# Two-layer modulated network: the second layer's attention as a pipeline over chunks, and row rings of eight tiles

## The edit

- Rings of eight: XR goes from 4 to 8 for gathered and result rows of both layers, and the two layers share their semaphores. In layer 0 GpSimd first issues 8 gathers, then in turn four gathers and four scatters.
- The second layer's attention becomes a pipeline in which every chunk goes through all steps, interleaved by hand on each engine. ScalarE weighs the first pick and normalizes rows (scale and bias of one activation). TensorE transposes the normalized rows before the modulation, and ScalarE applies the modulation per partition as it copies the transposed rows out (columns_in, columns_router). The mean square is a matmul by a matrix of 1/128 (ones_c). The residual is a second matmul by diag_g into the same accumulation. GpSimd takes the inverse standard deviations by a power of -0.5, and modulates the rows that are saved for the second experts.
- The preparation of weights (w4_s, wo_g, diag_g, modT) goes ahead of the first experts, and the rescaling of mf_s and phase_s ahead of the attention, behind ScalarE's last work on the first experts' tiles.
- The tail: ScalarE weighs the first pick, GpSimd takes the inverse root, and VectorE does scaling and modulation in one operation.

```diff
-XR = 4
+XR = 8
+BATCHED = 4
 PICKS = 2 * NTILE
-LEAD = 6
...
+XT1, PA, PX, PS, PG, BK1, XT2, SQ1 = range(8)
+SCORE = (SQ1, XT1)
...
-            for j in range(ST0 + LEAD):
-                if j < ST0:
+            for j in range(XR):
+                take_rows(0, j, xl0)
+            for b in range(0, ST0, BATCHED):
+                for j in range(b + XR, min(b + XR + BATCHED, ST0)):
                     take_rows(0, j, xl0)
-                if j >= LEAD:
-                    put_rows(0, j - LEAD, ys0)
+                for j in range(b, b + BATCHED):
+                    put_rows(0, j, ys0)
+
+            def inverse_std(c, moments_done, done):
+
+                pool.wait_ge(S[moments_done], c + 1)
+                nc.gpsimd.tensor_scalar(ln_nmr[:, c, :], ln_mv[:, c, :, 0], -1.0, None, ALU.mult)
+                then(nc.gpsimd.tensor_scalar(ln_rs[:, c, :], ln_mv[:, c, :, 1], LN_EPS, None, ALU.add))
+                then(nc.gpsimd.tensor_tensor(ln_rs[:, c, :], ln_rs[:, c, :], eps_s[:, 3:4].broadcast_to([P, CT]), ALU.pow))
+                nc.gpsimd.tensor_tensor(ln_nmr[:, c, :], ln_nmr[:, c, :], ln_rs[:, c, :], ALU.mult).then_inc(S[done], 1)
+
+            def rows_router(c):
+
+                h = h_tok[:, c * CT:(c + 1) * CT, :]
+                wide = lambda k: mod[:, 1, c // 2, k, :].unsqueeze(1).broadcast_to([P, CT, C])
+                pool.wait_ge(S["t2_ps"], c + 1)
+                then(nc.gpsimd.tensor_tensor(h, h, wide(CB), ALU.mult))
+                nc.gpsimd.tensor_tensor(h, h, wide(SB), ALU.add).then_inc(S["rows1"], 1)
 
             for c in range(NCHUNK):
-                ts = slice(c * CT, (c + 1) * CT)
-                pool.wait_ge(S["xn_ready"], c + 1)
-                pool.wait_ge(S["rms_sum"], c + 1)
...
+            for c in range(NCHUNK):
+                inverse_std(c, "ln2", "rs2")
+                if c:
+                    rows_router(c - 1)
+            rows_router(NCHUNK - 1)
...
+            for c in range(NCHUNK):
+                ss = ssum[:, c * CT:(c + 1) * CT]
+                pool.wait_ge(S["o_sq"], c + 1)
+                then(nc.gpsimd.tensor_scalar(ss, ss, RMS_EPS2, None, ALU.add))
+                nc.gpsimd.tensor_tensor(ss, ss, eps_s[:, 3:4].broadcast_to([P, CT]), ALU.pow).then_inc(S["o_rstd"], 1)
...
             act.wait_ge(S["in_phase"], 16)
             nc.scalar.activation(mf_s[:, :, H1:2 * H1], mf_s[:, :, H1:2 * H1], ACT.Copy, scale=1.0 / (2 * PI)).then_inc(S["phase_done"], 1)
             nc.scalar.activation(phase_s[:, :, :], phase_s[:, :, :], ACT.Identity, bias=eps_s[:, 2:3], scale=1.0 / (2 * PI)).then_inc(S["phase_done"], 1)
+            act.preload_act_table_set(LOG_EXP)
+
+            def weigh_first(l, c, y):
+
+                act.wait_ge(gathered[l, c], 16 * 2)
+                for t in range(c * CT, (c + 1) * CT):
+                    ins = nc.scalar.activation(y[0][:, t, :], y[0][:, t, :], ACT.Copy, scale=wts[:, 0, t:t + 1])
+                ins.then_inc(S["y_scaled"], 1)
+
+            def normed(c, rs_done, done):
+
+                act.wait_ge(S[rs_done], c + 1)
+                for t in range(CT):
+                    ins = nc.scalar.activation(h_tok[:, c * CT + t, :], x_tok[:, c * CT + t, :], ACT.Identity,
+                                               bias=ln_nmr[:, c, t:t + 1], scale=ln_rs[:, c, t:t + 1])
+                ins.then_inc(S[done], 1)
+
+            def columns_in(c):
+
+                b = c // 2
+                act.wait_ge(S["t1_ps"], c + 1)
+                act.wait_ge(S["prep_done"], 1)
+                nc.scalar.activation(chunk_of(hT, c), bank(XT1), ACT.Identity, bias=modT[:, b, 1:2], scale=modT[:, b, 0:1]).then_inc(S["hT1"], 1)
+                if c:
+                    act.wait_ge(S["ss_ps"], c)
+                nc.scalar.activation(sq1[:, :], bank(XT1), ACT.Square, bias=modT[:, b, 1:2], scale=modT[:, b, 0:1]).then_inc(S["sq1"], 1)
+
+            def rms_columns(c):
+
+                act.wait_ge(S["ss_ps"], c + 1)
+                if c >= 2:
+                    act.wait_ge(S["p4_ps"], 4 * (c - 1))
+                then(nc.scalar.activation(xnT[:, c % 2, :], bank(SQ1), ACT.Ln, bias=eps_s[:, 0:1]))
+                nc.scalar.activation(xnT[:, c % 2, :], xnT[:, c % 2, :], ACT.Exp, scale=-0.5).then_inc(S["rms1"], 1)
+
+            def sigmoids(c):
+                cs = slice(c * CHUNK, (c + 1) * CHUNK)
+                act.wait_ge(S["p4_ps"], 4 * c + 2)
+                nc.scalar.activation(sideT[:, cs], bank(PS), ACT.Sigmoid).then_inc(S["p4_side"], 1)
+                act.wait_ge(S["p4_ps"], 4 * c + 3)
+                nc.scalar.activation(aT[:, cs], bank(PA), ACT.Sigmoid, bias=vec[:, V["ba"]]).then_inc(S["p4_a"], 1)
+                act.wait_ge(S["p4_ps"], 4 * c + 4)
+                nc.scalar.activation(gateT[:, cs], bank(PG), ACT.Sigmoid).then_inc(S["p4_gate"], 1)
+
...
+            def normed_in(c):
+                normed(c, "rs1", "xhat1")
+
+            def normed_out(c):
+                normed(c, "rs2", "xhat2")
+
+            weigh_first(0, 0, y0)
+            weigh_first(0, 1, y0)
+            normed_in(0)
+            columns_in(0)
+            weigh_first(0, 2, y0)
+            rms_columns(0)
+            normed_in(1)
+            columns_in(1)
+            weigh_first(0, 3, y0)
+            rms_columns(1)
             act.preload_act_table_set(SIGMOID)
-            for c in range(NCHUNK):
-                sigmoids(c)
+            sigmoids(0)
+            normed_in(2)
+            columns_in(2)
+            sigmoids(1)
             act.preload_act_table_set(LOG_EXP)
-            for c in range(NCHUNK + 2):
-                if c < NCHUNK:
-                    rstd(3, c)
-                if c > 1:
-                    columns_router(c - 2)
+            rms_columns(2)
+            normed_in(3)
+            columns_in(3)
+            normed_out(0)
+            rms_columns(3)
+            act.preload_act_table_set(SIGMOID)
+            columns_router(0)
+            sigmoids(2)
+            normed_out(1)
+            columns_router(1)
+            sigmoids(3)
+            act.preload_act_table_set(LOG_EXP)
+            normed_out(2)
...
+            def squares(c):
+
                 act.wait_ge(S["o_mix"], c + 1)
                 for t in range(c * CT, (c + 1) * CT):
-                    ins = nc.scalar.activation(o1sq[:, t, :], o1[:, t, :], ACT.Square, accum_out=ssum[:, t:t + 1])
-                then(ins)
...
+            def rows_in(c):
+                pe.wait_ge(S["xhat1"], c + 1)
+                if c:
+                    pe.wait_ge(S["sq1"], c)
+                for t in range(CT):
+                    last = nc.tensor.transpose(ps[:, XT1, t * P:(t + 1) * P], h_tok[:, c * CT + t, :], ident)
+                last.then_inc(S["t1_ps"], 1)
+
+            def mean_square(c):
+                pe.wait_ge(S["sq1"], c + 1)
+                if c:
+                    pe.wait_ge(S["xn1"], c)
+                nc.tensor.matmul(bank(SQ1), ones_c[:, :], sq1[:, :], start=True, stop=True).then_inc(S["ss_ps"], 1)
+
             def project_in(c):
 
-                pe.wait_ge(S["hT_sb"], 2 * NCHUNK + (NCHUNK if c % 2 else c + 1))
-                if c >= 2:
-                    pe.wait_ge(S["p4_gate"], c - 1)
-                    pe.wait_ge(S["x_added"], NCHUNK + c - 1)
-                for m, b in enumerate(PROJ[c % 2]):
-                    nc.tensor.matmul(bank(b), w4_s[:, m, :], chunk_of(hT, c), start=True, stop=True).then_inc(S["p4_ps"], 1)
+                pe.wait_ge(S["xn1"], c + 1)
+                for m, b, free in ((1, PX, "b_gated"), (2, PS, "p4_side"), (0, PA, "p4_a"), (3, PG, "p4_gate")):
+                    if c:
+                        pe.wait_ge(S[free], c)
+                    nc.tensor.matmul(bank(b), w4_s[:, m, :], xnT[:, c % 2, :], start=True, stop=True).then_inc(S["p4_ps"], 1)
 
             def project_back(c):
                 pe.wait_ge(S["gated_y"], c + 1)
+                if c:
+                    pe.wait_ge(S["x1_added"], c)
+                h = chunk_of(hT, c)
                 for t in range(CT):
-                    last = nc.tensor.matmul(ps[:, PROJ[c % 2][1], t * P:(t + 1) * P], gateT[:, c * CHUNK + t * P:c * CHUNK + (t + 1) * P],
-                                            wo_g[:, c // 2, :], start=True, stop=True)
-                last.then_inc(S["o_ps"], 1)
-
...
+            def rows_router(c):
+                pe.wait_ge(S["xhat2"], c + 1)
+                if c:
+                    pe.wait_ge(S["hT2"], c)
+                for t in range(CT):
+                    last = nc.tensor.transpose(ps[:, XT2, t * P:(t + 1) * P], h_tok[:, c * CT + t, :], ident)
+                last.then_inc(S["t2_ps"], 1)
+
...
+                pe.wait_ge(S["hT2"], c + 1)
+                pe.wait_ge(S["xn1"], NCHUNK)
+                if c >= 2:
                     pe.wait_ge(S["logit_sb"], NCHUNK + c - 1)
...
+                for t in range(CT):
```

(160 more changed lines are left out.)

190 lines of the change are left out of this document (80 added, 110 removed), and 3 rows, old and new, of the table names.

## The computation

```python
# layer 0, experts: top 2 of 8, hidden 512, relu
x = x + gb * L0_ffn(h)                      # rows gathered by expert, put back by token
# layer 1, attention
h = layernorm(x) * (1 + ca) + sa            # ca, sa, ga: [batch, 128]
norm = sqrt(mean(h * h, -1) + 1e-5)
xn = h * (rms_weight / norm)
A = sigmoid(xn @ w_A + b_A)
x_el = xn @ w_x
sidegate = sigmoid(xn @ w_output)
gate = sigmoid(xn @ w_sidegate)
s_t = A_t * s_{t-1} + (x_el * sidegate)_t   # scan along the sequence
x = x + ga * ((gate * s) @ w_o + h)
# layer 1, experts: top 2 of 16, hidden 256
h = layernorm(x) * (1 + cb) + sb
out = sum over the two picks of weight * (tanh(mag) * cos(softplus(freq) + 0.1 + phase)) @ down
out = out * rsqrt(mean(out * out, -1) + 1e-6) * norm_w
x = x + gb * out
```

## Baseline

| | |
|---|---|
| time before, median of 3 | 830.16 us (828.38 to 835.23) |
| profiled execution, its time and its span | 829.45 us, 827.6 us |
| PE, DVE, ACT, POOL busy | 540.1, 559.5, 306.6, 411.2 us |
| first layer's expert tiles | 375 to 498 us of the span |
| rows of the first experts back on the chip | 505.4 us |
| second layer's attention, up to the last router scores | 505.4 to 600 us |
| routing of the second experts, up to the first gathered row | 600 to 632 us |
| second experts' first and second half | 632 to 716 us, 724 to 797 us |
| rows back, tail, store | 797 to 828 us |

### One profiled run, no edit

How to read it: one execution, slowest core, us unless ns; L and a number is a source line. 1 busy time by engine, 2 the same in 40 slices (tenths; PEclk the granted TensorE clock), 3 DMA queues, 4 the chain that set the end, 5 groups by cost and what they waited for, 6 DMA issues and landing times.

```text
span 827.6 us, 8703 instructions
## 1 busy us (share of the span) xinstructions
PE 540.1 (65%) x1820; PEld 280.6 (34%) x1821; DVE 559.5 (68%) x1091; ACT 306.6 (37%) x616; POOL 411.2 (50%) x291
## 2 busy tenths in 40 slices
PE   3658889679888959418888890056504777377740
PEld 1323333333333324215656560023402222155530
DVE  6765698779599988493223335936794788856547
ACT  3365453364535623002222221372101655690003
POOL 0067879478777958015566651110004666056650
PEclk9869889798978989758999996577555999787875
DMA  5044345123222420361111124000100114311124
GB/s 158 4 155 151 131 138 197 62 79 123 81 77 79 128 76 26 138 282 41 39 44 38 42 41 127 0 1 0 52 0 26 45 37 40 108 35 38 44 68 120
DMA packets 36657, 63.51 MB, mean 77 GB/s; under 512 B 5202, under 2 KB 22164, under 8 KB 36116
## 3 DMA queue, kind: packets, MB, share of 16 engines
q1 hardware_dynamic: 30996, 51.64, 18.4%
q0 software_dynamic: 5632, 11.55, 5.6%
HBM read 53.99 MB, written 9.18 MB: 76 GB/s over the span
## 4 chain that ended last, share of the span: by engine, by line
PE 43%; DVE 29%; issue 9%; ACT 7%; DMA 4%; DVEq 3%; another core or an unknown queue 2%; POOL 1%; SPq 1%; ACTq 0%; POOLq 0%
PE ps L853 12%; PE ps L953 8%; DVE hs L1303 4%; PE ps L938 4%; PE ps L822 4%; PE ps L847 3%; DVE h_tok L1106 3%; PE ps L945 2%; DVEq L1360 2%; DVE prod L1313 2%; DVE p_hot L1194 2%; PE ps L1037 1%; PE ps L1056 1%; DVE freq L1476 1%
## 5 line engine op out<-in xcount | busy, mean ns | idle before, releaser
L428 POOL TENSOR_TENSOR bu<-uT,b_sb 128x1024 f32<-128x1024 f32 x64 | 149.1, 2349 | 33.5 <-DVE uT L1283 33.5
L853 PE MATMUL ps<-prod,cst 128*128 128x512 f32 x256 | 140.3, 698 | 0.5 <-DVE yT L1323 0.3
L396 POOL DMA_INDIRECT y_dram<-ys,rows_i x88 | 87.7, 996 | 88.7 <-DVE ys L1533 37.6
L390 POOL DMA_INDIRECT xl<-h_dram,rows_i x88 | 89.3, 1015 | 49.5 <-issue 23.3
L560 ACT ACTIVATE ps<-dtT,neg_a 128x512 f32<-128x512 f32 x128 | 84.9, 682 | 52.1 <-DVE hs L1303 50.4
L439 POOL TENSOR_TENSOR prod<-hs,c_sb 128x1024 f32<-128x1024 f32 x32 | 75.1, 2348 | 56.4 <-DVE hs L1303 49.1
L1303 DVE TENSOR_TENSOR_SCAN hs<-ps,bu 128x512 f32<-128x512 f32 x64 | 74.1, 1207 | 25.4 <-ACT ps L560 22.7
L853 PEld LDWEIGHTS ps<-prod,cst 128*128 128x128 f32 x256 | 54.0, 222 | 89.8 <-issue 86.4
L1303 DVE TENSOR_TENSOR_SCAN hs<-ps,carry,bu 128x512 f32<-128x512 f32 x64 | 78.1, 1267 | 6.5 <-ACT ps L560 6.0
L847 PE MATMUL ps<-bc_f,sel_f 32*128 32x512 f32 x64 | 43.6, 766 | 50.9 <-DVE prod L1313 50.9
L1037 PE MATMUL ps<-mf_s,xt 128*128 x96 | 55.7, 667 | 19.6 <-ACT xt L629 8.7
(11 more groups left out here) (220 smaller groups left out, 941.4 us busy)
## 6 DMA issues: line engine op xcount, KB each, us to landing
b_sb<-b_rows SPq DMA_DIRECT2D x32, 512.0 KB, 4.5
c_sb<-b_rows SPq DMA_DIRECT2D x32, 256.0 KB, 3.6
w_s<-in_w SPq DMA_DIRECT2D x17, 256.0 KB, 4.1
mf_s<-in_mf SPq DMA_DIRECT2D x1, 4096.0 KB, 17.2
h_dram<-h_tok SPq DMA_DIRECT2D x8, 256.0 KB
b_s<-in_b SPq DMA_DIRECT2D x1, 2048.0 KB, 8.0
phase_s<-in_phase SPq DMA_DIRECT2D x1, 2048.0 KB, 23.0
down_s<-in_down SPq DMA_DIRECT2D x1, 2048.0 KB, 7.7
```

The lines of the kernel that those rows point to most:

```text
L390: pool.indirect_dma_start(xl[:, j % XR, :], None, h_dram[l], bass.IndirectOffsetOnAxis(ap=rows_i[:, 0, j:j + 1], axis=0)).then_inc(loaded[ ...
L396: pool.indirect_dma_start(y_dram[l], bass.IndirectOffsetOnAxis(ap=rows_i[:, 1, j:j + 1], axis=0), ys[:, j % XR, :], None).then_inc(saved[l ...
L428: nc.gpsimd.tensor_tensor(bu[:, g % RING, :, :], uT[:, c % 2, :, :], b_sb[:, k % BRING, g % 2, :].unsqueeze(1).broadcast_to([P, ND, CHUNK] ...
L853: last = nc.tensor.matmul(bank(Y_BANK + d), ident, prod[:, g % RING, d, :], start=n == 0, stop=n == NS - 1)
```

## A guess before measuring

Where changed, the kernel was taken as bound by one engine after another, not throughput. From 830.2 us, attention 25, first experts 14 and tail 3 less gave 788 us, 8 in 10 between 773 and 803.

## Timing with the edit

Change in run time: +0.35%.

The changed kernel takes 835.1 us (median of 42 executions), the kernel before 831.6 us (42 too); the ratio is 1.0035 with a 95% interval from 1.002 to 1.005. Single executions scatter by more than that, from 829.4 to 842.5 us in the changed kernel. The change made the kernel slower by a third of a per cent, where 5% less was forecast.

What follows compares the result with a forecast made beforehand.

Steps and rivals of the forecast that it cites:

- First experts, forecast 14 us less: First expert stage, 123 us before: rings of eight should bring it to 108 us, about 14 us less.
- The ring of four closes that circle: First experts: three tiles take 9.46 us, with a 2.1 us wait for VectorE's rows every round, because four buffers are too few.
- 2.7 us a tile: First experts: the pace expected with rings of eight, near GpSimd's 2.57 us per tile for gather and scatter when nothing stops it.
- Second experts, forecast unchanged: Second expert stage: no gain or loss was expected from the deeper rings.
- Not bound by their rings: Second experts: the ground given for no change, that their ring depth was not what limited them.
- Attention, forecast 25 us less: Second layer's attention, 95 us before (505 to 600): less VectorE work and rescalings off the path should give 68 to 70 us.
- price of a step: Attention: the four chunks were walked through with 0.7 to 1.3 us for each step, giving about 68 to 70 us.
- Tail, forecast 3 us less: End of the kernel: VectorE loses a 0.80 us operation and about as much for weighing per chunk, 3 us less net.
- the slower start: Tail: a cost, given no size of its own, set against VectorE's savings within the 3 us gain.
- My path to a slower kernel: Hand-made order locks the engines, attention takes 100 us or more, GpSimd's powers are slow: about 840 us; slower had chance 0.03.
- give nothing: Part of the path to about 840 us: the deeper rings bring no gain.

## Looking back

### Why the prediction was wrong

**The main cause.** The new attention pipeline gained 15 us, and the way in which GpSimd issues its indirect DMAs over rings of eight gave them back. Rings of eight with batches of four gathers and four scatters, put on the old kernel alone, made it 1.8% slower (845.5 against 830.1 us); with the new attention kept and GpSimd's issuing put back, the kernel was 1.5% faster than before (821.5 us, ratio 0.985). The product of both ratios, 1.018 times 0.985, is 1.003, the measured result within the 0.6% to which each is known. The tail took 4 us more, for a cause of its own. Two short fills on GpSimd (1.13 us) ahead of every fourth DMA, which only add work, took 20 us off the changed kernel, to 815.2 us.

These kernels show that GpSimd's issuing is the cause. The link is read from the traces: signals from TensorE reach ScalarE and VectorE up to 5 us late, and waits for them fill 29 to 33 us of the chain of waits of the first expert stage in the three kernels with batches and without pauses (a stage of 137 us), but 14 to 15 us in the four others (124 to 129 us), the kernel before among them. By what path inside the chip GpSimd's issuing holds the signals back is not shown.

**First experts, forecast 14 us less, measured 8 us more.** The step that failed is "The ring of four closes that circle": I read GpSimd's wait of 2.1 us for VectorE's rows, in every round of three tiles, as a ring of buffers that was too short, and expected 2.7 us a tile from a ring of eight. It became 3.3. The ring was not what VectorE waited for. The timeline of the kernel before shows VectorE's late operation and the scatters around it:

```profile
440.39 0.99 POOL L396 DMA_INDIRECT y_dram<-ys,rows_i  x1 [0.30 <-issue]
...
451.53 0.60 ACT L633 ACTIVATE ht<-ps 128x512 f32<-128x512 f32 x1 [3.24 <-remote]
...
453.20 0.29 DVE L1373 TENSOR_TENSOR ys<-ps,b_s 128x128 f32<-128x128 f32 x1 [3.16 <-remote]
...
453.77 0.99 POOL L396 DMA_INDIRECT y_dram<-ys,rows_i  x1 [2.02 <-DVE ys L1373]
```

The buffer that VectorE writes at 453.20 was last scattered by the DMA issued at 440.39, four scatters ahead of the one at 453.77, and the trace's semaphore records have that one's landing at 442.5. The buffer had been free for over 10 us. VectorE waited for a late signal, as ScalarE did, not for a buffer. A deeper ring had nothing to gain here, and the batches made each delay longer: ahead of its output rows VectorE waited five times for an unnamed releaser, 4.9 to 5.8 us each, where the kernel before had eight such waits of 2.3 to 3.6 us. Their sum hardly grew (26.1 us from 24.1), but such waits fill 33 us of the chain of waits, which holds only what ended last, instead of 14. The forecast of 2.7 us a tile took the tiles without a delay for the rule.

**Second experts, forecast unchanged, measured 10 us more.** "Not bound by their rings" was true, and no ground for "and stay": a deeper ring also lets GpSimd issue 15 gathers in a row (626.1 to 644.7 us, 1.25 us apart from the second on), and at 641 us all engines but GpSimd stop. These rows are from the timeline:

```profile
645.12 0.38 ACT L805 ACTIVATE fabs<-ps 128x256 f32<-128x256 f32 x1 [3.87 <-remote]
...
645.83 2.05 PE L1172 MATMUL ps<-mf_s,xt 128*128 x2 [5.03 <-issue]
...
647.48 1.88 POOL L405 DMA_INDIRECT xl<-h_dram,rows_i  x1 [2.79 <-remote]
```

Two matmuls take 2.05 us behind the stop, against 1.02 us shortly ahead of it: the granted clock is 0.50 from 645 to 650 us, the lower level of 1.2 GHz, where it was 1.00 from 640 to 641. For the whole stretch it is 0.81 where it was 0.92, and TensorE is busy for 67.6 us there instead of 60.6 with the same work. With gathers held four tiles ahead again and taken in turn with scatters in the first stage, the stretch went from 99.1 to 90.8 us, with the pauses to 87.6. That shows the issuing as the cause for the stretch, not for this one stop: an instruction packet moved at 641 us, and in the kernel before and with the issuing put back TensorE pauses for 1.0 to 1.6 us near such packets, so the loading of code may have a part in it.

**Attention, forecast 25 us less, measured 15 us less.** The mechanism was right and the size was not: from the first weighing at 518.4 us to the last scores at 597.8 us it takes 79 us (95 before), where I had walked the four chunks through to 68 to 70 us with 0.7 to 1.3 us a step. The term that was too small is that price of a step. These pieces of the chain of waits show which steps were longer:

```profile
536.75 4.55 PE ps L1106 x8
...
549.21 5.16 PE ps L1106 x8
...
555.01 1.28 ACT L763
...
590.26 0.24 POOL ln_nmr L478
590.50 0.06 issue
590.56 0.23 POOL ln_rs L479
590.80 0.07 issue
590.87 1.04 POOL ln_rs L480
591.92 0.07 issue
591.99 0.21 POOL ln_nmr L481
592.20 0.02 issue
592.22 1.66 ACT h_tok L705 x4
```

The four small GpSimd operations on 128x4 numbers take 2 us together, half of it the power; normalizing a chunk takes 1.66 us; four projections take 4.6 to 5.2 us at a granted clock of 0.71 in this stretch, where 3.4 would follow from the 0.86 us that such a pair of matmuls takes in the first experts. The chain of waits passes through them one behind the other. Three loads of a function table on ScalarE stand in this chain too, 1.28 us each.

**Tail, forecast 3 us less, measured 4 us more.** VectorE did lose its operations, but GpSimd's power took 1.03 to 1.45 us where ScalarE's logarithm and exponential had taken 0.30 and 0.20, so that the last addition came only 0.5 us sooner behind the first load (21.1 us instead of 21.6), and the program ended 6.9 us behind it instead of 2.7. I had priced the slower start but not a later end. With the root on ScalarE again the stretch fell from 28.0 to 21.4 us, 2.9 below the kernel before: the forecast gain of 3 us was there, and GpSimd had cost 6.6.

**The other side.** My path to a slower kernel was engines that lock one another in the attention, which would take 100 us or more. The attention got faster, and the kernel got slower by the rings, which in that sentence merely "give nothing".

### What to carry to other kernels

- Before a ring is made deeper, find the buffer that the late engine writes and see when its last DMA landed. If it had been free for long (10 us here), the ring isn't what binds. Waits with an unnamed releaser that end on two engines almost together were late signals in this kernel.
- Let GpSimd issue indirect DMAs no further ahead than the consumers need, and break its runs: gathers tied to the progress of their consumer and taken in turn with scatters were worth 1.6% of this kernel (835.1 to 821.5 us), short pauses 2.4% (to 815.2).
- Small operations cost latency and not throughput: a power on 128x4 numbers is a step of 1 us on GpSimd, and on a path through every chunk it counts each time. Ask also what engine does the last work of the program.

### What the hardware showed that I had not expected

- While GpSimd issues indirect DMAs in a run, 1.25 to 1.29 us apart, signals from TensorE to other engines can be held back for several microseconds and then come all together (six within 0.26 us). After 12 gathers in a row at the start of the first experts ScalarE waited 5.2 us and VectorE 5.8 us; in the kernel before, which issues 7 in a row there, neither waited for an unnamed releaser until 398 us. Not every run of six or more is followed by it, and with pauses every four DMAs 14 us of such waits remained in the first stage, as many as in the kernel before. The rule behind it is open.
- In the four profiled kernels with the new tail whose inverse root was on GpSimd, 27.9 to 28.3 us passed from the first load of result rows to the end; without that work 21.4 us. The last byte was stored by 835.0 us of 839.9 in the changed kernel and by 826.9 of 827.6 in the one before. The late work on GpSimd is the cause, as the kernel without it shows; what fills the 4 us more behind the last byte isn't in the trace.
